# A recurrent layer with a gated coupling network: U and V double buffered over three tiles, first layers by three products

## The chip, the cores and the metric

The kernel runs on the 8 cores of one Trainium2 chip. Each core computes one of the 8 batch entries, with the same program and no exchange between cores. The metric is the device time of the slowest core, in microseconds: the median of three runs before is 817.28 (817.07 to 818.23).

## The reference

Input x has the shape (8, 4096, 1024), all of it float32. Cut to what matters:

```python
xn = layernorm(x)                                   # over the 1024 features
# s: recurrence over time, a linear layer, and a depthwise convolution of 5 taps
S_t = a * S_(t-1) + (1 - a) * xn_t
s = S @ W.T + b + conv5(xn) + conv_b
# g: three cycles of a coupling network
gf = global_net(mean over time of xn)               # one number per batch entry
out = xn
for _ in range(3):
    h = gelu(out @ w1 + b1)                         # 1024 -> 1024
    h = gelu(h @ w2 + b2)                           # 1024 -> 512
    h = gelu(h @ w3 + b3)                           # 512 -> 256
    tf = sigmoid(h @ w4 + b4)                       # 256 -> 1
    coupling = 0.1 + range * (0.7 * gf + 0.3 * tf - 0.5) * 2
    out = out + coupling * twist(out)               # [p_r, -p_i, -o_r, o_i] of quarters of the features
y = x + s * silu(out)
```

The coupling is one number per time step, and twist only swaps and negates quarters. So `out` of each cycle is alpha * xn + beta * twist(xn), and the first layer of each cycle is alpha * U + beta * V with U = xn @ w1 and V = twist(xn) @ w1. U and V are computed once per tile.

## The kernel before, in words

Time lies in the free dimension: a tile is 256 time steps, with the 1024 features as 8 chunks of 128 partitions. There are 16 tiles (k = 0 to 15). Matmuls are 128 x 128 weights on 256 columns, bf16 into PSUM, whose 8 banks hold 512 columns of float32 each.

The start loads x in its other layout (x_n, 16 blocks of 1 MB, into a ring of seven buffers that serve other ends later). VectorE takes mean and variance (`stats`, L565), Pool the inverse root (L339), VectorE transposes them (`spread`, L586), Pool writes them to scr_stats in HBM. PE sums x_n with those weights (`z_sum`, L786). The sum goes through the global network (L898 to L927) and gives c0col and c1col (L758, L759), without which VectorE can't make a coupling (`coupling`, L642). U and V of tile 0, with layers 2 to 4 of its first cycle, are done inside the start.

For each tile the work is this:
- `mean_spread` on SyncE's queue fills xn[k % 3] with minus the mean, `add_x` on Pool's queue adds x_t to it by DMA, `normalise` (VectorE, L591) multiplies by the inverse root, `cast_x` (ScalarE, L410) makes the bf16 copy xnb, `halo` (Pool, L359) the edges for the convolution.
- `u_net` and `v_net` (PE, L810, L820): 64 matmuls each. V needs negated weights, w1n. ScalarE takes GELU of U for cycle 1 (`gelu_u`, L418) and copies U and V to SBUF (`keep_uv`, L424), of which there is one buffer each.
- cycle c: `layer2`, `layer3`, `layer4` (32, 8 and 2 matmuls), with GELU after each on ScalarE (`gelu2`, `gelu3`) and a tanh (`tanh_k`). VectorE makes alpha and beta and from these the next first layer `pre` in four parts of 512 columns (`cycle1`, `cycle2`), and ScalarE its GELU (`gelu_pre`, L434).
- `scan` (VectorE, L604) is the recurrence, `cast_scan` (ScalarE) its bf16 copy svb; `attention` (PE, L862) is the linear layer and the convolution, 8 x (8 + 5) matmuls; ScalarE copies it from PSUM with the bias (`evict`, L459).
- `rotate` (VectorE, L697) makes the last cycle's output in Zb, ScalarE takes Silu into Gb (`tanh_out`, L469), which needs another function table than GELU; `finish` (VectorE, L716) multiplies Gb by the attention, Pool's queue adds x by DMA (`add_residual`), SyncE's queue stores y_t.

Every engine works through its own list in order, written out by hand: L761 to L776 for VectorE, L505 to L548 for ScalarE, L929 to L958 for PE. The software pipeline spans two tiles: in iteration k PE does attention(k) around cycle 1's layers of tile k, then U and V of tile k+1, then cycle 2's layers of tile k beside cycle 0's of tile k+1. PSUM banks are handed out by the list of `place` calls (L69 to L109); a group waits until the holder before it is emptied (`emptied`, L251).

Of the kernel before, what the change touches and what calls it, by code (L numbers as in the profile page):

```python
# [38 lines left out]

def build_nc():  # L40
# [28 lines left out]
    for j in range(4):  # L69
        place(("u", 0, j), (2 * j) % 6)  # L70
        place(("v", 0, j), (2 * j + 1) % 6)
    place(("l2", 0, 0, 0), 2)
    place(("l2", 0, 0, 1), 3)
    place(("l3", 0, 0), 4)
    place(("l4", 0, 0), 5)
    place("gz", 4)
    place("g1", 5)
    place("g2", 6)
    place("g3", 7)
    for k in range(NT):  # L80
# [24 lines left out]
        if k + 1 < NT:
            place(("l3", k + 1, 0), 5)
        place(("l4", k, 2), 6)
        if k + 1 < NT:
            place(("l4", k + 1, 0), 7)  # L109

    with ExitStack() as ctx:
# [10 lines left out]
        w1n = sb("w1n", [P, 4, D], BF16)  # L122
# [39 lines left out]
        pre = sb("pre", [P, 4, 2, TT], F32)  # L162
        tk = [sb(f"tk{i}", [P, TT], F32) for i in range(3)]
# [14 lines left out]
        ring = [xn[2], sv_[0], Gb, Zb, xr[0], xr[1], sv_[1]]  # L178
        NR = len(ring)
# [4 lines left out]
        def bl(t):  # L184
            return t[:].rearrange("p (b f) -> p b f", b=2)
# [9 lines left out]
        s_rl = [sem(f"s_rl{i}") for i in range(7)]  # L195
# [18 lines left out]
        s_w1n = sem("s_w1n")  # L214
# [21 lines left out]
        s_uv = sem("s_uv")  # L236
        s_h1 = [sem(f"s_h1_{i}") for i in range(3)]
# [6 lines left out]
        s_ev = sem("s_ev")  # L244
# [6 lines left out]
        def emptied(key):  # L251
# [21 lines left out]
        def _(sync):  # L273
# [745 lines left out]
```

## Time and profile before

| | before |
|---|---|
| median of three runs | 817.28 us |
| the profiled execution, its own time | 818.89 us |
| its span (slowest core, core 3) | 817.3 us |
| spans of the other cores | 810.9 to 814.3 us |
| PE busy | 685.0 us, 84% (6060 matmuls) |
| VectorE busy | 584.5 us, 72% |
| ScalarE busy | 534.8 us, 65% |
| Pool busy | 96.2 us, 12% |
| DMA | 103 GB/s over the span |

The span runs from the first to the last instruction of a core; the device time holds 1.6 us more. Busy times are those of the instructions, and the matmuls' ends are modelled, so they overlap a little. In the timelines a row merges neighbours of one line and operation: start, duration from the first start to the last end, engine, line, output and inputs, count, and in brackets how long the engine was idle before and who ended that.

### The profile page before, as it was taken

What the parts mean: (1) busy time and instruction counts of PE and PEld (TensorE: products, weight loads), DVE (VectorE), ACT (ScalarE), POOL (GpSimd) and SP (SyncE); (2) the same over time, 40 slices, a digit from 0 to 9 for tenths busy, and PEclk for the clock granted to TensorE, in tenths of its full rate; (3) what the DMA queues carried; (4) which work ended last, traced back from release to release, by engine and by line L of the source; (5) the groups of instructions that cost most, each with busy time, mean ns of one, the idle gap of its engine ahead of it and who ended that gap; (6) DMA issues with size and microseconds to landing.
All of it is one profiled execution on the core that took longest, in us unless ns stands there. A gap on an engine that the chain in (4) does not pass through costs nothing.

```text
span 817.3 us, 16816 instructions; the slowest of 8 cores (810.9 to 817.3 us)
## 1 busy us (share of the span) xinstructions
PE 685.0 (84%) x6060; PEld 572.9 (70%) x6060; DVE 584.5 (72%) x902; ACT 534.8 (65%) x1066; POOL 96.2 (12%) x149
## 2 busy tenths in 40 slices
PE   0139555999999999999999999999999999999540
PEld 0117133888888888888888888888888888888420
DVE  0369745818787878787878787878787878786851
ACT  0004103558787878787878787878787878787621
POOL 1026530000101010101010101010101010100000
PEclk9969865999999999999999999999999999999865
DMA  8997874002545454544354444444544444413044
GB/s 147 229 294 232 258 219 116 2 1 60 96 126 97 123 97 123 99 126 96 123 98 124 96 124 97 128 94 123 98 130 91 128 93 130 92 53 78 27 103 103
DMA packets 28352, 95.52 MB, mean 117 GB/s; under 512 B 2800, under 2 KB 17136, under 8 KB 19184
## 3 DMA queue, kind: packets, MB, share of 16 engines
q0 software_dynamic: 5936, 36.21, 25.1%
q1 hardware_dynamic: 22336, 58.25, 21.7%
q8 instruction: 50, 0.82, 0.4%
q14 instruction: 30, 0.25, 0.1%
HBM read 67.68 MB, written 16.81 MB: 103 GB/s over the span
## 4 chain that ended last, share of the span: by engine, by line
PE 68%; ACT 9%; DVE 8%; DMA 6%; issue 5%; POOL 1%; ACTq 0%; SPq 0%; DVEq 0%; POOLq 0%
PE pb L840 20%; PE pb L870 14%; PE pb L816 9%; PE pb L828 9%; PE pb L873 9%; DMA Zb<-x_n 6%; PE pb L850 5%; DVE bnst L570 4%; ACT h L438 2%; ACT h L421 2%; PE pb L858 1%; ACT Gb L473 1%; ACT h L451 1%; ACT L421 1%; POOL stat L339 1%
## 5 line engine op out<-in xcount | busy, mean ns | idle before, releaser
L840 PE MATMUL pb<-h,w2b 128*128 128x256 bf16 x1536 | 182.5, 278 | 18.3 <-ACT h L438 16.5
L840 PEld LDWEIGHTS pb<-h,w2b 128*128 128x128 bf16 x1536 | 151.3, 99 | 44.1 <-issue 24.8
L438 ACT ACTIVATE h<-pre,svec_s 128x256 bf16<-128x256 f32 x256 | 116.1, 522 | 47.1 <-DVE pre L661 45.2
L870 PE MATMUL pb<-svb,wtsb 128*128 128x256 bf16 x1024 | 132.7, 272 | 1.0
L816 PE MATMUL pb<-xnb,w1b 128*128 128x256 bf16 x1024 | 124.7, 274 | 0.0
L643 DVE TENSOR_SCALAR tk<-tk,c1col,c0col 128x256 f32<-128x256 f32 x48 | 19.8, 412 | 135.0 <-ACT tk L456 134.8
L816 PEld LDWEIGHTS pb<-xnb,w1b 128*128 128x128 bf16 x1024 | 99.8, 98 | 15.2 <-issue 1.0
L870 PEld LDWEIGHTS pb<-svb,wtsb 128*128 128x128 bf16 x1024 | 99.0, 98 | 15.1 <-issue 3.6
L445 ACT ACTIVATE h<-pb,svec_s 128x256 bf16<-128x256 f32 x192 | 78.7, 471 | 40.5 <-PE pb L840 38.6
L873 PE MATMUL pb<-xnb,diag 128*128 128x256 bf16 x640 | 91.0, 272 | 0.0
L828 PE MATMUL pb<-xnb,w1b 128*128 128x256 bf16 x512 | 87.3, 272 | 0.0
L610 DVE TENSOR_TENSOR_SCAN scanb<-a_s,carry,xn 128x256 f32<-128x256 f32 x128 | 83.9, 729 | 0.0
L828 PE MATMUL pb<-xnb,w1n 128*128 128x256 bf16 x512 | 76.9, 271 | 0.0
L421 ACT ACTIVATE h<-pb,svec_s 128x256 bf16<-128x256 f32 x128 | 55.5, 504 | 24.5 <-PE pb L816 24.3
L465 ACT ACTIVATE sret<-pb,bsum 128x256 f32<-128x256 f32 x128 | 53.3, 467 | 26.9 <-PE pb L873 26.9
L873 PEld LDWEIGHTS pb<-xnb,diag 128*128 128x128 bf16 x640 | 62.3, 97 | 7.7
L451 ACT ACTIVATE h<-pb,svec_s 128x256 bf16<-128x256 f32 x96 | 40.2, 470 | 28.3 <-PE pb L850 27.8
L412 ACT ACTIVATE xnb<-xn 128x2048 bf16<-128x2048 f32 x16 | 30.5, 1909 | 38.9 <-DVE xn L602 38.9
L828 PEld LDWEIGHTS pb<-xnb,w1b 128*128 128x128 bf16 x512 | 49.7, 97 | 6.9
L828 PEld LDWEIGHTS pb<-xnb,w1n 128*128 128x128 bf16 x512 | 49.6, 97 | 6.7
L850 PE MATMUL pb<-h,w3b 128*128 128x256 bf16 x384 | 50.0, 272 | 2.6 <-ACT h L445 2.6
L376 POOL DMA_DIRECT2D xn<-x_t x14 | 12.1, 866 | 332.4 <-DMA xn<-MR 332.4
(111 smaller groups left out, 930.3 us busy)
## 6 DMA issues: line engine op xcount, KB each, us to landing
xr<-x_t POOLq DMA_DIRECT2D x16, 1024.0 KB, 8.8
y_t<-xr SPq DMA_DIRECT2D x16, 1024.0 KB, 4.7
xn<-MR SPq DMA_DIRECT2D x14, 1024.0 KB, 5.0
xn<-x_t POOLq DMA_DIRECT2D x14, 1024.0 KB, 8.8
sret<-x_n SPq DMA_DIRECT2D x5, 1024.0 KB, 28.0
xr<-x_n SPq DMA_DIRECT2D x4, 1024.0 KB, 29.7
MR<-scr_stats SPq DMA_DIRECT2D x14, 256.0 KB, 6.1
xn<-x_n SPq DMA_DIRECT2D x3, 1024.0 KB, 21.1
```

Of the source, the lines that this page charges most:

```text
L421: act.activation(out=h1[1][:, 2 * j + m, :], in_=bank[:, m * TT:(m + 1) * TT], func=AF.Gelu, bias=svec[:, SV_B1 + 2 * j + m:SV_B1 + 2 * j ...
L438: act.activation(out=h1[0][:, 2 * j + m, :], in_=pre[:, n % 4, m, :], func=AF.Gelu, bias=svec[:, SV_B1 + 2 * j + m:SV_B1 + 2 * j + m + 1]) ...
L445: act.activation(out=h2[c == 0][:, e, :], in_=bank[:, m * TT:(m + 1) * TT], func=AF.Gelu, bias=svec[:, SV_B2 + e:SV_B2 + e + 1]).then_inc( ...
L451: act.activation(out=h3[c == 0][:, m, :], in_=bank[:, m * TT:(m + 1) * TT], func=AF.Gelu, bias=svec[:, SV_B3 + m:SV_B3 + m + 1]).then_inc( ...
L465: a = act.activation(out=ct(sv_[k % 2])[:, e, :], in_=bank[:, m * TT:(m + 1) * TT], func=AF.Identity, bias=bsum[:, e:e + 1])
L610: s = dve.tensor_tensor_scan(out=scanb[:, c, :], data0=a_s[:, c:c + 1].broadcast_to([P, TT]), data1=ct(xn[k % 3])[:, c, :], initial=carry[ ...
L816: i = pe.matmul(out=bank[:, m * TT:(m + 1) * TT], lhsT=w1b[:, cc, e], rhs=x[:, cc, 2:TT + 2], start=(cc == 0), stop=(cc == NCH - 1))
L828: i = pe.matmul(out=bank[:, m * TT:(m + 1) * TT], lhsT=w, rhs=x[:, cc, 2:TT + 2], start=(n == 0), stop=(n == NCH - 1))
L840: i = pe.matmul(out=bank[:, m * TT:(m + 1) * TT], lhsT=w2b[:, cc, e * P:(e + 1) * P], rhs=h1[c == 0][:, cc, :], start=(cc == 0), stop=(cc ...
L850: i = pe.matmul(out=bank[:, m * TT:(m + 1) * TT], lhsT=w3b[:, cc, m * P:(m + 1) * P], rhs=h2[c == 0][:, cc, :], start=(cc == 0), stop=(cc ...
L870: pe.matmul(out=o, lhsT=wtsb[:, c, e * P:(e + 1) * P], rhs=svb[:, c, :], start=(c == 0), stop=False)
L873: i = pe.matmul(out=o, lhsT=diag[:, e * 5 + t, :], rhs=xnb[k % 2][:, e, t:t + TT], start=False, stop=(t == 4))
```

## The change

- **Pipeline.** U, V, h1, h2, tk0 and svb are double buffered, xnb threefold, so that the work spans three tiles: in iteration k stand attention of tile k-1, cycle 2's layers of tile k, cycle 1's of tile k+1, cycle 0's of tiles k+1 and k+2, and U and V of tile k+2. The lists of all engines are written anew. VectorE's is cycle2(k), finish(k-1), normalise and xdiff(k+2), cycle1(k+1), rotate(k), scan(k+1).
- **First layers by three products.** The features are reordered on the host (ORDER), so that twist pairs chunks 0, 1, 4, 5 with 2, 3, 6, 7. VectorE makes the difference xdf and the sum xsm of these halves (`xdiff`) and once the sum of weights w1s. PE computes a shared product (4 matmuls per output chunk), ScalarE writes its negative into V's bank (`seed_v`), and U and V are accumulated onto the shared product and onto that seed, 4 matmuls per chunk each.
- **Attention from PSUM.** `evict` is gone; `finish` on VectorE adds the bias and multiplies by the gate, 8 operations that read PSUM directly, in place in Z, which is also Silu's input and output, and the buffer that x is added to and y stored from.
- **cycle1 and cycle2** work on 1024 columns at once (two parts instead of four), both products ahead of both sums. rotate's four sums become two.
- **Start.** Weights are laid out in chunks of 1024 columns on the host; the load of w1 is issued after the second x_n block has landed. The ring has six or four buffers and a list of its own; z_sum stands between U and V of tiles 0 and 1, which are both done in the start. `scale_w` moves from VectorE to ScalarE and behind the global network, with two buffers for four loads; Pool's 40 selects for `diag` move behind the statistics; scan(0) moves behind cycle1(0).

The core of the diff, in the order ScalarE (`seed_v`, `gate`, the list), VectorE (`xdiff`, `finish`, the list), PE (the list), SyncE (from the loads of w_ret_t, of which 2 and 3 wait for scale_w(0) and scale_w(1)):

```diff
+            def seed_v(k, j):
+                bank = filled(("s", k, j))
+                vb, _, before = slot[("v", k, j)]
+                act.wait_ge(*(done(before) if k == 0 and j < 2 else emptied(before)))
+                act.activation(out=pb[vb][:], in_=bank[:], func=AF.Copy, scale=-1.0).then_inc(s_ns, 1)
...
+            def gate(k):
                 act.wait_ge(s_out3, k + 1)
-                if k >= 1:
-                    act.wait_ge(s_fin, k)
-                act.activation(out=Gb[:], in_=Zb[:], func=AF.Silu).then_inc(s_tg, 1)
+                act.activation(out=Z[k % 2][:], in_=Z[k % 2][:], func=AF.Silu).then_inc(s_tg, 1)
...
+            for k in range(NT):
+                if k + 1 < NT:
+                    gelu3(k + 1, 0)
+                    tanh_k(k + 1, 0)
+                gelu_pre(k, 2, 0)
+                gelu_pre(k, 2, 1)
+                gelu2(k, 2, 0)
+                if k + 2 < NT:
+                    cast_x(k + 2)
+                gelu2(k, 2, 1)
+                if k + 2 < NT:
+                    seed_v(k + 2, 0)
+                gelu3(k, 2)
+                if k + 2 < NT:
+                    seed_v(k + 2, 1)
+                tanh_k(k, 2)
+                if k + 2 < NT:
+                    take_u(k + 2, 0)
+                    take_v(k + 2, 0)
+                    take_u(k + 2, 1)
+                    take_v(k + 2, 1)
+                    seed_v(k + 2, 2)
+                    seed_v(k + 2, 3)
+                if k + 1 < NT:
+                    gelu_pre(k + 1, 1, 0)
+                    gelu_pre(k + 1, 1, 1)
+                    gelu2(k + 1, 1, 0)
+                    gelu2(k + 1, 1, 1)
+                if k + 2 < NT:
+                    take_u(k + 2, 2)
+                    take_v(k + 2, 2)
+                if k + 1 < NT:
+                    gelu3(k + 1, 1)
+                if k + 2 < NT:
+                    take_u(k + 2, 3)
+                    take_v(k + 2, 3)
+                if k + 1 < NT:
+                    tanh_k(k + 1, 1)
+                gate(k)
+                if k + 2 < NT:
+                    gelu2(k + 2, 0, 0)
+                    gelu2(k + 2, 0, 1)
                 if k + 1 < NT:
                     cast_scan(k + 1)
...
+            def xdiff(k):
+                dve.wait_ge(s_xn, k + 1)
+                if k >= 1:
+                    dve.wait_ge(*done(("v", k - 1, 3)))
+                x = sides(xn[k % 3])
+                dve.tensor_sub(out=xdf[:].rearrange("p (g i) t -> p g (i t)", g=2), in0=x[:, :, 1, :],
+                               in1=x[:, :, 0, :])
+                dve.tensor_add(out=xsm[:].rearrange("p (g i) t -> p g (i t)", g=2), in0=x[:, :, 1, :],
+                               in1=x[:, :, 0, :]).then_inc(s_xd, 1)
...
             def finish(k):
                 dve.wait_ge(s_tg, k + 1)
-                dve.wait_ge(s_ev, 4 * k + 4)
-                if k >= 2:
-                    dve.wait_ge(s_out[k % 2], 16 * (k // 2))
-                dve.tensor_mul(out=xr[k % 2][:], in0=Gb[:], in1=sv_[k % 2][:]).then_inc(s_fin, 1)
+                z = Z[k % 2]
+                for d in range(4):
+                    b, before, _ = slot[("a", k, d)]
+                    dve.wait_ge(s_full[b], before + 1)
+                    for m in (0, 1):
+                        e = 2 * d + m
+                        i = dve.scalar_tensor_tensor(out=z[:, e, :], in0=pb[b][:, m * TT:(m + 1) * TT],
+                                                     scalar=bsum[:, e:e + 1], in1=z[:, e, :],
+                                                     op0=ALU.add, op1=ALU.mult)
+                    i.then_inc(s_fa, 1)
...
+            cycle1(0)
+            scan(0)
             for k in range(NT):
-                cycle1(k)
-                if k >= 1:
-                    rotate(k - 1)
-                else:
-                    for i in range(4):
-                        scale_w(i)
                 cycle2(k)
-                if k + 1 < NT:
-                    scan(k + 1)
-                if k + 2 < NT:
-                    normalise(k + 2)
                 if k >= 1:
                     finish(k - 1)
-            rotate(NT - 1)
+                if k + 2 < NT:
+                    normalise(k + 2)
+                    xdiff(k + 2)
+                if k + 1 < NT:
+                    cycle1(k + 1)
+                rotate(k)
+                if k + 1 < NT:
+                    scan(k + 1)
             finish(NT - 1)
...
             for k in range(NT):
                 if k >= 1:
-                    for e in range(6):
-                        attention(k, e)
-                layer2(k, 1)
+                    for e in (0, 1, 2):
+                        attention(k - 1, e)
+                if k + 1 < NT:
+                    layer3(k + 1, 0)
                 if k >= 1:
-                    attention(k, 6)
-                layer3(k, 1)
+                    attention(k - 1, 3)
+                    attention(k - 1, 4)
+                if k + 1 < NT:
+                    layer4(k + 1, 0)
                 if k >= 1:
-                    attention(k, 7)
-                layer4(k, 1)
...
+                    for e in (5, 6, 7):
+                        attention(k - 1, e)
                 layer2(k, 2)
-                if k + 1 < NT:
-                    layer2(k + 1, 0)
+                if k + 2 < NT:
+                    shared(k + 2, 0)
                 layer3(k, 2)
-                if k + 1 < NT:
-                    layer3(k + 1, 0)
+                if k + 2 < NT:
+                    shared(k + 2, 1)
                 layer4(k, 2)
-                if k + 1 < NT:
-                    layer4(k + 1, 0)
+                if k + 2 < NT:
+                    for j in (0, 1):
+                        u_net(k + 2, j)
+                        v_net(k + 2, j)
+                    shared(k + 2, 2)
+                    shared(k + 2, 3)
+                if k + 1 < NT:
+                    layer2(k + 1, 1)
+                if k + 2 < NT:
+                    u_net(k + 2, 2)
+                    v_net(k + 2, 2)
+                if k + 1 < NT:
+                    layer3(k + 1, 1)
+                if k + 2 < NT:
+                    u_net(k + 2, 3)
+                    v_net(k + 2, 3)
+                if k + 1 < NT:
+                    layer4(k + 1, 1)
+                if k + 2 < NT:
+                    layer2(k + 2, 0)
+            for e in range(8):
+                attention(NT - 1, e)
...
+            w_load(0)
+            w_load(1)
+            mr_load(2)
+            sync.wait_ge(s_z, 13)
+            mean_spread(2)
+            w_load(2)
+            w_load(3)
             for k in range(NT + 1):
...
+                if k + 3 < NT:
+                    mr_load(k + 3)
                 if k >= 1:
                     sync.wait_ge(s_xa[(k - 1) % 2], 16 * ((k - 1) // 2 + 1))
-                    sync.dma_start(out=yt[k - 1], in_=xr[(k - 1) % 2][:]).then_inc(s_out[(k - 1) % 2], 16)
+                    sync.dma_start(out=yt[k - 1], in_=flat(Z[(k - 1) % 2])).then_inc(s_out[(k - 1) % 2], 16)
+                if k + 3 < NT:
+                    sync.wait_ge(s_out3, k + 1)
+                    mean_spread(k + 3)
```

## Rows read from the trace of the kernel before

**Rows 1.** The page's first line.

```profile
span 817.3 us, 16816 instructions; the slowest of 8 cores (810.9 to 817.3 us)
```

**Rows 2.** Busy time by stretch, 400 to 480: PE, PEld, DVE, ACT, POOL, clock, DMA.

```profile
400.00:480.00 80.00, 78.64 (x704) 67.91 (x703) 64.53 (x93) 65.38 (x130) 7.97 (x8) 1.00 0.47 113
```

**Rows 3.** Timeline of one steady tile, PE: start, us, engine, line, operation.

```profile
399.83 0.27 PE L858 MATMUL pb<-h,w4b 128*128 128x256 bf16 x1
399.94 1.92 PE L816 MATMUL pb<-xnb,w1b 128*128 128x256 bf16 x16
...
430.46 1.04 PE L870 MATMUL pb<-svb,wtsb 128*128 128x256 bf16 x8
...
433.30 3.66 PE L840 MATMUL pb<-h,w2b 128*128 128x256 bf16 x32
...
440.73 1.92 PE L816 MATMUL pb<-xnb,w1b 128*128 128x256 bf16 x16
```

**Rows 4.** Timeline of the same tile, ACT.

```profile
401.20 1.28 ACT L473 ACT_TABLE_LOAD   x1
...
407.25 0.59 ACT L428 ACTIVATE Us<-pb 128x512 f32<-128x512 f32 x1
407.72 0.60 ACT L431 ACTIVATE Vs<-pb 128x512 f32<-128x512 f32 x1
...
430.72 0.84 ACT L465 ACTIVATE sret<-pb,bsum 128x256 f32<-128x256 f32 x2 [0.26 <-PE pb L873]
431.45 1.70 ACT L438 ACTIVATE h<-pre,svec_s 128x256 bf16<-128x256 f32 x4
...
434.29 1.91 ACT L412 ACTIVATE xnb<-xn 128x2048 bf16<-128x2048 f32 x1
```

**Rows 5.** Timeline of the same tile, DVE.

```profile
401.29 0.41 DVE L643 TENSOR_SCALAR tk<-tk,c1col,c0col 128x256 f32<-128x256 f32 x1 [1.87 <-ACT tk L456]
...
403.14 0.69 DVE L681 TENSOR_TENSOR pre<-ab,Us 128x512 f32<-128x512 f32 x1 [0.17 <-DVE ab L675]
...
410.37 5.24 DVE L610 TENSOR_TENSOR_SCAN scanb<-a_s,carry,xn 128x256 f32<-128x256 f32 x8
...
433.11 2.29 DVE L705 TENSOR_TENSOR Zb<-kt,xn 128x2048 f32<-128x2048 f32 x1
```

**Rows 6.** Timeline of the start, DVE and ACT.

```profile
23.15 2.47 DVE L570 BATCH_NORM_STATS2 bnst<-xn 128x6 f32<-128x512 f32 x4 [16.05 <-DMA xn<-x_n]
...
108.37 2.45 DVE L570 BATCH_NORM_STATS2 bnst<-sret 128x6 f32<-128x512 f32 x4
...
126.47 0.15 DVE L759 TENSOR_SCALAR c1col<-srb 128x1 f32<-128x1 f32 x1
...
142.61 0.47 ACT L456 ACTIVATE tk<-pb,half_b 128x256 f32<-128x256 f32 x1 [0.51 <-PE pb L858]
```

**Rows 7.** Three stretches of 1.5 us; the last three columns are clock, DMA share, GB/s.

```profile
65.00:66.50 1.50, 1.50 (x16) 1.32 (x15) 1.50 (x4) 0.34 (x2) 1.50 (x8) 1.00 1.03 317
...
78.50:80.00 1.50, 0.64 (x7) 0.52 (x6) 1.29 (x7) 0.81 (x2) 0.00 (x0) 1.00 0.00 0
...
786.50:788.00 1.50, 0.58 (x3) 0.19 (x2) 0.00 (x0) 0.85 (x3) 0.00 (x0) 1.00 1.00 208
```

**Rows 8.** Timeline of the tail, all engines.

```profile
776.13 0.59 PE L840 MATMUL pb<-h,w2b 128*128 128x256 bf16 x2 [8.93 <-ACT h L438]
...
777.41 1.71 ACT L438 ACTIVATE h<-pre,svec_s 128x256 bf16<-128x256 f32 x4 [0.63 <-DVE pre L688]
...
779.26 5.39 PE L840 MATMUL pb<-h,w2b 128*128 128x256 bf16 x26 [0.21 <-ACT h L438]
...
801.49 2.29 DVE L721 TENSOR_TENSOR xr<-Gb,sret 128x2048 f32<-128x2048 f32 x1 [3.58 <-ACT Gb L473]
```

**Rows 9.** The page's DMA issues: KB each, median us from issue to landing.

```profile
xr<-x_t POOLq DMA_DIRECT2D x16, 1024.0 KB, 8.8
...
xn<-MR SPq DMA_DIRECT2D x14, 1024.0 KB, 5.0
```

More of the change, by code:

```diff
@@ new lines, in _ @@
+            gelu2(1, 0, 1)
+            gelu_pre(0, 1, 0)
+            gelu_pre(0, 1, 1)
+            gelu2(0, 1, 0)
+            gelu2(0, 1, 1)
+            gelu3(0, 1)
+            tanh_k(0, 1)
+            for i in range(4):
+                scale_w(i)
+            cast_scan(0)
+            for k in range(NT):
+                if k + 1 < NT:
[39 more added lines that the diff above has]
+                    gelu2(k + 2, 0, 1)
@@ L658, in add @@
[L658 to L668 removed]
+                settle(coupling(0, k))
+                U, V = Us[k % 2], Vs[k % 2]
@@ new lines, in cycle1 @@
+                for h in (0, 1):
+                    n = 4 * k + h
+                    dve.wait_ge(s_uv, 4 * k + 2 * h + 2)
+                    if k >= 1:
+                        dve.wait_ge(s_h1[2], 8 * (k - 1) + 4 * h + 4)
+                    dve.tensor_mul(out=pre[:, n % 2, :, :], in0=four(tk0[k % 2][:]),
+                                   in1=V[:, 4 * h:4 * h + 4, :]).then_inc(s_pm, 1)
+                for h in (0, 1):
+                    finish_pre(4 * k + h, U[:, 4 * h:4 * h + 4, :])
@@ L691, in cycle2 @@
-                mul(0)
-                for j in range(4):
-                    if j + 1 < 4:
-                        mul(j + 1)
-                    add(j)
+                U, V = Us[k % 2], Vs[k % 2]
+                for h in (0, 1):
+                    n = 4 * k + 2 + h
+                    dve.wait_ge(s_h1[1], 8 * k + 4 * h + 4)
+                    dve.tensor_mul(out=pre[:, n % 2, :, :], in0=four(al2), in1=U[:, 4 * h:4 * h + 4, :])
+                    dve.tensor_mul(out=V[:, 4 * h:4 * h + 4, :], in0=four(be2),
+                                   in1=V[:, 4 * h:4 * h + 4, :]).then_inc(s_pm, 1)
@@ L808, in spread, with shared @@
                 m.then_inc(s_sp, 1)
+            def shared(k, j):
+                bank, full = empty(("s", k, j))
+                if j == 0:
+                    pe.wait_ge(s_cast, k + 1)
+                for m in (0, 1):
+                    e = slice((2 * j + m) * P, (2 * j + m + 1) * P)
+                    for n, cc in enumerate((0, 1, 4, 5)):
+                        i = pe.matmul(out=bank[:, m * TT:(m + 1) * TT], lhsT=w1s[:, n, e],
+                                      rhs=xnb[k % 3][:, cc, 2:TT + 2], start=(m == 0 and n == 0), stop=(n == 3), skip_group_check=(m == 1))
+                i.then_inc(full, 1)
@@ L895, in _ @@
             layer4(0, 0)
-            for i in range(4, NT):
-                z_sum(i)
+            z_sum(8)
+            z_sum(9)
+            shared(1, 0)
+            shared(1, 1)
+            z_sum(10)
+            z_sum(11)
+            for j in (0, 1):
+                u_net(1, j)
+                v_net(1, j)
+            z_sum(12)
+            z_sum(13)
+            shared(1, 2)
+            shared(1, 3)
+            for j in (2, 3):
+                u_net(1, j)
+                v_net(1, j)
+            z_sum(14)
+            z_sum(15)
             bank, full = empty("gz")
```

596 lines of the change are left out of this document (293 added, 303 removed).

## The prediction

> **What bounds the kernel now.** I read the span and the stretches first [rows 1, 2], then the timelines of one tile, engine by engine, then start and tail. An 80 us stretch of the middle shows PE busy 78.6, DVE 64.5, ACT 65.4, and the clock granted whole, 2.4 GHz [rows 2]. The reader should see that the margin is thin: some 81% for each of the other two. A tile repeats every 40.79 us (first-layer matmuls start at 399.94 and at 440.73) [rows 3]. Less the 0.27 of the last one, 16 first-layer matmuls follow each other at (1.92 - 0.27) / 15 = 0.110 us, 32 of layer 2 at (3.66 - 0.27) / 31 = 0.1093 [rows 3]. A tile has 358 matmuls: 128 x 0.110 + 230 x 0.1093 = 39.2, so 1.6 us are waits. PE sets the middle. Start and end don't belong to it: the per-tile work waits for c1col, ready at 126.6 [rows 6], and in the tail PE stands for 8.9 us at once [rows 8].
>
> **Matmuls removed.** U and V by three products: 8 x 4 shared, 8 x 4 for U, 8 x 4 for V, 96 in place of 128. The tile has 326, 96 x 0.110 + 230 x 0.1093 = 35.7 us, 3.5 less. The extra work is off PE:
> - ScalarE gains four seeds of 512 columns (pace 0.47, as the copy of U to that of V, 407.25 to 407.72) and loses eight evictions (two in 0.84, so a pace of 0.37) [rows 4]: 1.9 - 3.0 = -1.1 us.
> - VectorE: twelve operations of 512 elements take (410.37 - 403.14) / 12 = 0.60 each, one of 2048 takes 2.29, 2.21 less the overlap of 0.08 that the small ones show [rows 5]. On that line 1024 elements cost 1.14 and 256 cost 0.34. xdiff adds 2 x 1.14. finish becomes 8 operations of 256 that read PSUM, for one of 2.2; no row has such an operation, so I take 0.37, near the 0.34, with bounds 0.30 and 0.50: 3.0 us. Total: cycle2 1.85 (401.29 to 403.14) + 6 x 1.14 = 8.7, finish 3.0, normalise 2.2, xdiff 2.3, cycle1 0.6 + 4 x 1.14 = 5.1, rotate 2.2 + 2 x 2.21 + 2 x 1.14 = 8.9, scan 5.24 + 0.3 [rows 5]: 35.7 us. That is as much as PE, so three in-order queues must interlock well to reach 36.
>
> **Walk through one steady tile.** Time 0 is the end of the eight attention groups in iteration k. Signals cost 0.26 from PE's next issue to ACT (430.46 to 430.72 [rows 3, 4]) and 0.14 from ACT's end to PE (779.12 to 779.26 [rows 8]); between ACT and DVE I take 0.1.
> 1. layer2(k,2) runs 0 to 3.5. Its GELU inputs were made under the attention: tanh after layer4(k+1,0) is 4.3 us earlier, and 0.26 + 0.37 + 3.3 (eight GELUs at 0.40: four take 1.70) fits. No wait, 0.4 to spare; lost cover costs what exceeds it.
> 2. shared(k+2,0) needs cast_x(k+2). ScalarE has it behind gelu2(k,2,0), ready for it at 2.75, but it also needs normalise(k+2), which VectorE queues behind finish(k-1), and finish now reads the last attention bank from PSUM, full only at 0.26. So finish ends at 1.0, normalise at 3.3, cast_x (1.91 [rows 4]) at 5.3, PE goes on at 5.45: a wait of 1.95. If finish and normalise were free it would be 1.3.
> 3. layer4(k,2) waits 0.25 for gelu3, behind shared(k+2,1).
> 4. u, v, u, v, shared, shared fill 8.55 to 13.85. Then PE has layer2(k+1,1), whose input is eight GELUs of `pre` that stand in ScalarE's queue behind seed_v(k+2,3), and this seed needs the shared product that PE has just issued. 13.85 + 0.26 + seed 0.47 + 7 x 0.403 + 0.52 + 0.13 = 18.05 [rows 4]. Only 6 matmuls (0.66) fit in: a wait of 3.55. Before, the GELUs of cycle 1 lay beside attention. cycle1 itself is ready by 10.5, so VectorE isn't the cause.
> 5. 26 matmuls to 20.9, then 16 + 8 + 16 + 2 + 32 and the attention and layers of the next iteration, 114, without a further wait (gelu2(k+2,0) is done 0.5 before its use; it stands behind the Silu, as long as the cast of its size, and two table loads of 1.28 [rows 4]).
> Sum: 35.7 + 1.95 + 0.25 + 3.55 = 41.45 us. VectorE's chain in it: cycle2 waits for tanh(k+1,1) at 27.0, finish stands idle for the attention banks until 41.45; from there 23.9 us of work end at 25, 2 before the next tanh. The DMAs: mean_spread(k+3) follows rotate(k), ending 19.5; with 0.6 + 5.0 + 0.9 + 8.8 for issues and landings [rows 9] it gives 35, needed at 42.5. They are hidden with 7 to spare, also SP's y_t store, which now stands ahead of mean_spread: finish + 0.4 + 8.8 is 10.5, before 19.5. Pool's halo(k+1) stands ahead of add_x(k+3) and waits for normalise at 3.3, long before.
> So the matmuls removed (3.5) are more than eaten by waits (5.75 for 1.6): +0.66 per tile. Bounds: 41.0 (finish free, seeds quick) to 42.0 (0.50 per PSUM operation, longer seeds).
>
> **Start.** Before, the first statistics wait until 23.15, since weights and x_n share the queues [rows 6]. w1 is now issued behind two x_n blocks. Until the last x_n block lands, 16.8 MB of x_n, 2.1 of x_t and 9.4 of weights (as f32) must be read. At 320 GB/s (317 in a full row [rows 7]) that is 88 us, plus 4 before the first bytes and some 6 for ring waits (before, the DMAs stood still around 79, with 0 GB/s [rows 7]): 98. From the last block's statistics (108.37) to c1col ready (126.62) it was 18.3 [rows 6]; with that, c1col is ready at 117. Bounds 109 (no gap) and 126.6 (no gain). VectorE's scan(0) and scale_w, and Pool's 40 selects for diag, leave the statistics chain; weight_sums (4096 bf16 columns, at most 4.4 at the f32 pace) and xdiff(0), xdiff(1) (2.3 each) join it. I cost both at nothing, since between the statistics VectorE waits for blocks to land; if the chain became the bound, they would cost 9.
> **Entry.** From c1col: tanh(0,1) after about 16 us, as before (143.08 - 126.62 = 16.5 [rows 6]); then scale_w, now on ScalarE, 8 of 1024 columns at about 1.0 (between 0.47 at 512 and 1.9 at 2048 [rows 4]), whose second half waits for loads issued only when the first half frees Z: 12 us; cast_scan 1.9, gelu3, layer4, tanh 2.1, eight GELUs 3.3. Time 0 of k=0 is c1col + 35, that of k=1 76.45. A load of 1 MB landed in 5.0 to 8.8 us [rows 9]; I took 5.5: 0 to +4.
> **Tail.** From time 0 of k=13: attention ends 41.5, tanh(14,2) 49, tanh(15,1) 59, scan(15) holds VectorE until 63.5 (rotate 9 and scan 5.5 after tanh(14,2)), cycle2(15) until 72, its eight GELUs, a table load, layers 2 to 4 and tanh until 84, rotate 93, table and Silu 96.3, finish 99.3, then the 13.5 us from the end of the last product to the end of the span (803.78 to 817.3 [rows 1, 8]): 112.8.
> **Sum.** 117 + 76.45 + 12 x 41.45 + 112.8 = 803.7 us of span. The profiled execution took 818.89 for a span of 817.3, and the median is 817.28, 1.6 below that execution. So the median to expect is the span's number, 804. Against before: start -9.6, thirteen periods +8.6, entry and tail together about -12.6, as the before kernel ran 690.7 from c1col and this one 686.7.
>
> **Rivals.**
> - *PE's pace.* If my order of queues has more slack than I see, the tile takes 35.7 plus the old 1.5, 37.2, and the time is 803.7 - 13 x 4.2 = 749. For it: VectorE and ScalarE fit below 36. Against: two waits are in the written order of all three queues. The Trainium skill ("Perfetto Trace Analysis", Identifying the Most-Contended Engine) says to optimize that engine first; by its rule this case should win. 0.10.
> - *Slower: the clock falls in the 3.55 us wait.* After 8.93 us with nothing PE came back at half level: 26 matmuls took 5.39 instead of 3.0 [rows 8]. In 786.5 to 788, with three matmuls, the clock stayed whole [rows 7]. The new wait has six matmuls in 4.2 us, nearer to the second. Price 2.4 to 2.55 per tile, 14 tiles: up to 839. From 6 tiles on, it is slower than before. The Trainium skill ("TensorE: Matmul & The Clock Gate", HAM oscillation) describes just this, waits between bursts that halve the clock each time. 0.16.
> - *No earlier start*: 813. The loads may not go quicker in the new order. 0.12.
> - *More waits than I walked* (VectorE has 1 to 2 us to spare before rotate and cycle2): at +1.0 more per tile, 818 or above. 0.12.
> - That three products don't save matmuls is excluded by the count.
>
> **How the numbers follow.** The forecast has 0.50, with its own range 793 to 815 (start -8 to +9.6, tile -0.45 to +0.55, entry +4). What a measurement can tell from no change is 0.2%, 815.6 to 818.9. Faster: forecast 0.45, PE's pace 0.10, no earlier start 0.07, clock in few tiles 0.03: 0.65, from which I take 0.05 for cases not thought of: 0.60. Same: 0.09. Slower: 0.31. The range leaves out PE's pace and the worst of the clock: 784 to 834.
>
> **What would show it.** Right: first-layer groups 41.2 to 41.8 apart; PE idle 3 to 4 us ahead of layer2(k+1,1), released by ScalarE's GELU of `pre`; 1.5 to 2.2 us ahead of shared(k+2,0), released by the cast; c1col ready near 117; VectorE idle within finish, for PE. Wrong: a period near 37 (waits not there), a granted clock under full in the middle (second rival), the DVE never idle (VectorE the bound), c1col at 126.

## The result and the profile after

| | before | after |
|---|---|---|
| median, on one chip | 817.75 us | 828.38 us (827.35 to 828.91) |
| ratio, 95% interval | | 1.0128 [1.0111, 1.0146] |
| profiled execution, span of its slowest core | 817.3 us | 827.0 us (core 2) |
| PE busy | 685.0 us, 6060 matmuls | 654.3 us, 5552 matmuls |
| VectorE busy | 584.5 us | 619.8 us |

The change makes the kernel 1.3% slower, where the forecast was 804 us, faster. The time is near that of the rival *the clock falls in the 3.55 us wait*, and inside the range. Some executions of any of these kernels run some per cent longer, with one die at a lower granted clock; the times and ratios here are those of the others.

First the page's line of the span and one of its groups, then the stretch of 400 to 480 (PE, PEld, DVE, ACT, POOL, clock, DMA share, GB/s), which answer to [rows 1, 2]:

```profile
span 827.0 us, 15626 instructions; the slowest of 8 cores (815.5 to 827.0 us)
...
L919 PE MATMUL pb<-h,w2b 128*128 128x256 bf16 x1536 | 216.2, 301 | 48.7 <-ACT h L488 48.7
...
L886 PE MATMUL pb<-xnb,w1s 128*128 128x256 bf16 x512 | 65.5, 276 | 25.5 <-ACT xnb L451 25.5
```

```profile
400.00:480.00 80.00, 70.81 (x579) 57.70 (x578) 66.64 (x82) 56.79 (x112) 5.25 (x7) 0.91 0.39 99
```

The clock is the news. It was granted whole in this stretch before [rows 2], and is at 0.91 of it now. The second row shows layer 2 (L919) waiting 48.7 us for ScalarE's GELU of `pre` (L488), the third the shared product waiting 25.5 us for the cast of x (L451): 14 times 1.8.

The timeline of PE in one tile, core 2, which answers to [rows 3]:

```profile
410.85 3.66 PE L919 MATMUL pb<-h,w2b 128*128 128x256 bf16 x32
416.40 1.04 PE L886 MATMUL pb<-xnb,w1s 128*128 128x256 bf16 x8 [1.89 <-ACT xnb L451]
...
423.12 1.92 PE L886 MATMUL pb<-xnb,w1s 128*128 128x256 bf16 x16
427.02 0.52 PE L919 MATMUL pb<-h,w2b 128*128 128x256 bf16 x2 [1.98 <-ACT h L488]
427.81 0.58 PE L919 MATMUL pb<-h,w2b 128*128 128x256 bf16 x2 [0.28 <-ACT h L488]
428.61 0.58 PE L919 MATMUL pb<-h,w2b 128*128 128x256 bf16 x2 [0.22 <-ACT h L488]
429.41 5.19 PE L919 MATMUL pb<-h,w2b 128*128 128x256 bf16 x26 [0.22 <-ACT h L488]
```

Both waits of the walk are there, with their sizes and releasers. But PE comes out of the second one at a lower clock: two matmuls take 0.52 to 0.58 (0.38 in a tile without a fall), and the 26 behind them 5.19 in place of 3.00. The same group in five tiles on end, by the same timeline:

```profile
214.14 3.00 PE L919 MATMUL pb<-h,w2b 128*128 128x256 bf16 x26 [0.42 <-ACT h L488]
...
249.78 1.92 PE L886 MATMUL pb<-xnb,w1s 128*128 128x256 bf16 x16
253.38 0.38 PE L919 MATMUL pb<-h,w2b 128*128 128x256 bf16 x2 [1.68 <-ACT h L488]
...
255.78 4.67 PE L919 MATMUL pb<-h,w2b 128*128 128x256 bf16 x26 [0.42 <-ACT h L488]
...
299.09 5.50 PE L919 MATMUL pb<-h,w2b 128*128 128x256 bf16 x26 [0.22 <-ACT h L488]
...
343.22 3.95 PE L919 MATMUL pb<-h,w2b 128*128 128x256 bf16 x26 [0.21 <-ACT h L488]
...
385.81 4.67 PE L919 MATMUL pb<-h,w2b 128*128 128x256 bf16 x26 [0.42 <-ACT h L488]
```

Where a tile keeps its clock, the next one follows 41.64 us later (214.14 to 255.78), as walked; after a group of 5.50 it is 44.13. Over the twelve groups from 214.14 to 688.35 the excess above 3.00 is 18.1 us, 1.5 per tile, and only two of the twelve have none. The tile shown first has the longer wait, 1.98 us ahead of the first pair; in the other eleven it is 1.68 or 1.69, as in the row of 253.38. All eight cores show the same with other shares: of their 112 groups (k = 0 to 13) 80 fall, 8 to 12 of 14 on a core. Where records of a group are missing, the start of the matmuls behind it tells: 2.83 us after the group's start with the clock whole.

ScalarE ahead of that group, and VectorE in the same tile, which answer to [rows 4, 5]:

```profile
425.48 0.58 ACT L464 ACTIVATE pb<-pb 128x512 f32<-128x512 f32 x1 [0.59 <-PE pb L886]
425.98 3.29 ACT L488 ACTIVATE h<-pre,svec_s 128x256 bf16<-128x256 f32 x8
```

```profile
405.03 1.65 DVE L789 SCALAR_TENSOR_TENSOR Z<-pb,bsum,Z 128x256 f32<-128x256 f32 x4
408.28 0.88 DVE L789 SCALAR_TENSOR_TENSOR Z<-pb,bsum,Z 128x256 f32<-128x256 f32 x2 [1.60 <-PE pb L958]
411.12 0.88 DVE L789 SCALAR_TENSOR_TENSOR Z<-pb,bsum,Z 128x256 f32<-128x256 f32 x2 [1.96 <-PE pb L958]
411.92 2.28 DVE L672 TENSOR_TENSOR xn<-xn,MR 128x2048 f32<-128x2048 f32 x1
```

The last seed (L464) waits for the product that PE has just issued, and the eight GELUs stand behind it. `finish` (L789) stands idle for the attention banks, and `normalise` (L672) behind it. In the start, c1col comes 12.0 us before that of [rows 6]:

```profile
114.50 0.14 DVE L828 TENSOR_SCALAR c1col<-srb 128x1 f32<-128x1 f32 x1
```

### The profile page after: what moved, and what is told of

The parts are those of the page before. It is cut to its first block, busy times and chain, and to the rows that moved or that the text cites. A ratio compares the mean times of both kernels' runs of the same rounds, so it can differ in the third digit from the quotient of the medians.

```text
span 827.0 us, 15626 instructions; the slowest of 8 cores (815.5 to 827.0 us)
## 1 busy us (share of the span) xinstructions
PE 654.3 (79%) x5552; PEld 530.0 (64%) x5552; DVE 619.8 (75%) x846; ACT 531.2 (64%) x1010; POOL 87.7 (11%) x149
## 4 chain that ended last, share of the span: by engine, by line
PE 60%; ACT 12%; DVE 11%; DMA 9%; issue 5%; POOL 1%; ACTq 0%; DVEq 0%; SPq 0%; POOLq 0%
PE pb L919 16%; PE pb L954 12%; PE pb L958 7%; ACT h L488 7%; PE pb L897 6%; PE pb L886 6%; PE pb L907 6%; DMA w1b<-cn_w 5%; PE pb L930 5%; DVE xn L672 3%; ACT xnb L451 3%; DVE bnst L640 2%; PE pb L939 2%; DMA Us<-x_n 1%; DVE Z L789 1%
## 5 line engine op out<-in xcount | busy, mean ns | idle before, releaser
L919 PE MATMUL pb<-h,w2b 128*128 128x256 bf16 x1536 | 216.2, 301 | 48.7 <-ACT h L488 48.7
L919 PEld LDWEIGHTS pb<-h,w2b 128*128 128x128 bf16 x1536 | 159.2, 107 | 100.7 <-issue 70.7
L495 ACT ACTIVATE h<-pb,svec_s 128x256 bf16<-128x256 f32 x192 | 78.8, 471 | 107.4 <-PE pb L919 107.2
L488 ACT ACTIVATE h<-pre,svec_s 128x256 bf16<-128x256 f32 x256 | 105.2, 496 | 0.0
L789 DVE SCALAR_TENSOR_TENSOR Z<-pb,bsum,Z 128x256 f32<-128x256 f32 x128 | 54.1, 476 | 53.0 <-PE pb L958 49.5
L886 PE MATMUL pb<-xnb,w1s 128*128 128x256 bf16 x512 | 65.5, 276 | 25.5 <-ACT xnb L451 25.5
L464 ACT ACTIVATE pb<-pb 128x512 f32<-128x512 f32 x64 | 37.2, 582 | 57.7 <-PE pb L886 56.1
L886 PEld LDWEIGHTS pb<-xnb,w1s 128*128 128x128 bf16 x512 | 48.9, 99 | 37.5 <-issue 29.7
L897 PE MATMUL pb<-xdf,w1b 128*128 128x256 bf16 x512 | 67.0, 274 | 0.2
L907 PE MATMUL pb<-xsm,w1b 128*128 128x256 bf16 x512 | 66.4, 273 | 0.0
L469 ACT ACTIVATE h<-pb,svec_s 128x256 bf16<-128x256 f32 x128 | 53.7, 471 | 13.2 <-PE pb L897 12.3
L897 PEld LDWEIGHTS pb<-xdf,w1b 128*128 128x128 bf16 x512 | 49.2, 98 | 9.2 <-issue 2.2
L907 PEld LDWEIGHTS pb<-xsm,w1b 128*128 128x128 bf16 x512 | 50.1, 98 | 5.8
L451 ACT ACTIVATE xnb<-xn 128x2048 bf16<-128x2048 f32 x16 | 30.5, 1909 | 27.4 <-DVE xn L672 27.4
```

Source lines behind the costliest of these rows:

```text
L451: act.activation(out=xnb[k % 3][:, :, 2:TT + 2], in_=ct(xn[k % 3]), func=AF.Copy).then_inc(s_cast, 1)
L488: act.activation(out=h1[k % 2][:, e, :], in_=pre[:, n % 2, m, :], func=AF.Gelu, bias=svec[:, SV_B1 + e:SV_B1 + e + 1]).then_inc(s_h1[c], 1)
L495: act.activation(out=h2[k % 2][:, e, :], in_=bank[:, m * TT:(m + 1) * TT], func=AF.Gelu, bias=svec[:, SV_B2 + e:SV_B2 + e + 1]).then_inc(s ...
L789: i = dve.scalar_tensor_tensor(out=z[:, e, :], in0=pb[b][:, m * TT:(m + 1) * TT], scalar=bsum[:, e:e + 1], in1=z[:, e, :], op0=ALU.add, op ...
L886: i = pe.matmul(out=bank[:, m * TT:(m + 1) * TT], lhsT=w1s[:, n, e], rhs=xnb[k % 3][:, cc, 2:TT + 2], start=(m == 0 and n == 0), stop=(n = ...
L897: i = pe.matmul(out=bank[:, m * TT:(m + 1) * TT], lhsT=w1b[:, cc, e], rhs=xdf[:, n, :], start=False, stop=(n == 3), skip_group_check=True)
```

## The experiments

Each is a few lines against the changed kernel, and all but `e5` and `e9` keep its arithmetic. Ratios are against the kernel before, on the same chip. "The group" is the 26 matmuls of layer2(k+1,1).

**Filling the wait.** Filler in three variants (two sizes, two places), matmuls whose result nobody reads. First 16 of them in the wait (`e1`):

```diff
+            def fill(k, n):
+                pe.wait_ge(*emptied(("l4", k, 2)))
+                for _ in range(n):
+                    pe.matmul(out=pb[7][:, 0:TT], lhsT=w1s[:, 0, 0:P], rhs=w1s[:, 1, 0:TT], start=True, stop=True)
...
                     shared(k + 2, 3)
+                    fill(k, 16)
```

> The changed kernel with 16 matmuls of 256 columns more per tile, between shared(k+2,3) and layer2(k+1,1), into the idle bank 7 and read by nobody: TensorE works for 1.8 us of the 3.6 us in which it waited, and the wait itself ends at the same time. Theory (the clock falls because of this wait, and that is what separates 828 from the forecast 804): the 26-matmul groups of layer2(k+1,1) all take 3.0 us, none 4 to 5.5, the first-layer groups stand 41.6 us apart throughout, and the total is 808 to 811 although TensorE does more work. Rival (the clock is a by-product; the waits themselves, or VectorE and the queues, set the period of 43.3): the total stays at 828 or rises by up to 14 x 1.8 = 25 us if the filler isn't covered.

Measured: 810.1 us, ratio 0.9909 [0.9892, 0.9926]. 224 matmuls more make the kernel 18 us quicker than the changed one. The timeline of PE, core 3:

```profile
415.15 1.93 PE L886 MATMUL pb<-xnb,w1s 128*128 128x256 bf16 x16
416.92 1.91 PE L966 MATMUL pb<-w1s 128*128 128x256 bf16 x16
419.05 0.38 PE L919 MATMUL pb<-h,w2b 128*128 128x256 bf16 x2 [0.22 <-ACT h L488]
...
421.44 3.00 PE L919 MATMUL pb<-h,w2b 128*128 128x256 bf16 x26 [0.42 <-ACT h L488]
```

The group takes 3.00 in each of 14 tiles, 41.72 us apart. Over all eight cores one group of 112 falls (core 4):

```profile
414.36 4.67 PE L919 MATMUL pb<-h,w2b 128*128 128x256 bf16 x26 [0.42 <-ACT h L488]
```

The rival (waits alone) is out.

The control (`e7`) has `fill(k, 16)` behind layer2(k+1,1):

> The control to the run with 16 filler matmuls in the wait: the same 16 matmuls a tile, into the same bank and read by nobody, but right behind layer2(k+1,1), so that the wait of 3.6 us stays empty. Theory (it is where TensorE works that counts, not how much): the clock falls as in the changed kernel, the 26-matmul groups take 4 to 5.5 us in most tiles, and the filler adds 14 x 1.76 = 25 us where later waits don't absorb it (layer3 and layer4 behind it have none to give): 845 to 855. Rival (more matmuls per tile keep the clock up wherever they stand): 26-matmul groups of 3.0 us, 808 + 25 = 833 at most.

Measured: 856.3 us, ratio 1.0486 [1.0462, 1.0510]. One tile of core 4:

```profile
436.69 0.38 PE L919 MATMUL pb<-h,w2b 128*128 128x256 bf16 x2 [1.96 <-ACT h L488]
437.48 0.39 PE L919 MATMUL pb<-h,w2b 128*128 128x256 bf16 x2 [0.42 <-ACT h L488]
438.28 0.59 PE L919 MATMUL pb<-h,w2b 128*128 128x256 bf16 x2 [0.41 <-ACT h L488]
439.08 5.65 PE L919 MATMUL pb<-h,w2b 128*128 128x256 bf16 x26 [0.21 <-ACT h L488]
```

The same work in another place, and 46 us between them. From 213 to 756 every group that the trace holds is at 4.06 to 5.71, 45.03 us per tile; over eight cores 108 of 112 fall. The total is 1 us above the range expected.

Half the filler (`e8`), `fill(k, 8)` ahead of layer2(k+1,1):

> Half the filler in the wait: 8 matmuls (0.88 us), read by nobody, between shared(k+2,3) and layer2(k+1,1), which leaves 2.7 us of the 3.6. The period without any fall is 41.7 us and the total 810. If 2.7 us are short enough: 26-matmul groups of 3.0 us throughout and 808 to 811. If the fall needs only a wait of about this length: 4 to 5.5 us in a part of the tiles, and between 812 and 828. My expectation: falls in some tiles, 815.

Measured: 818.1 us, ratio 1.0018 [1.0006, 1.0030]. Two tiles of core 0:

```profile
383.23 4.67 PE L919 MATMUL pb<-h,w2b 128*128 128x256 bf16 x26 [0.42 <-ACT h L488]
...
426.82 3.00 PE L919 MATMUL pb<-h,w2b 128*128 128x256 bf16 x26 [0.42 <-ACT h L488]
```

Five of the 13 groups seen whole from 171.59 on fall, all at 4.67; the others are at 3.00. Over eight cores 44 of 112 fall, and the total is 3 us above the 815 expected. So this wait lies between the two, and a fall is no longer certain in any tile.

**Orders.** Real work in place of filler (`e2`):

```diff
                     shared(k + 2, 3)
+                    u_net(k + 2, 2)
+                    v_net(k + 2, 2)
                 if k + 1 < NT:
                     layer2(k + 1, 1)
-                if k + 2 < NT:
-                    u_net(k + 2, 2)
-                    v_net(k + 2, 2)
```

> The changed kernel with TensorE's order of one step changed: u_net and v_net (k+2, 2), 16 matmuls, run ahead of layer2(k+1,1) and no longer behind it. Nothing is added or removed. Clock theory: 1.8 us of the 3.6 us wait are filled with useful work, the clock stays at its upper level, all 26-matmul groups take 3.0; layer3(k+1,1) now follows layer2 directly and waits about 1.2 us for its GELU, so the period falls from 43.3 to about 41.1 and the total to about 799 to 803. Rival (the clock is harmless, only the length of waits counts): the period falls by 1.8 - 1.2 = 0.6 us, total about 820. A third: the new, shorter waits are cold all the same: 820 with 26-matmul groups of 4 to 5.5 us left.

Measured: 800.7 us, ratio 0.9799 [0.9780, 0.9818]. All groups of k = 0 to 13 are at 3.00, 41.02 us apart (core 7):

```profile
417.82 3.00 PE L919 MATMUL pb<-h,w2b 128*128 128x256 bf16 x26 [0.42 <-ACT h L488]
...
458.81 3.00 PE L919 MATMUL pb<-h,w2b 128*128 128x256 bf16 x26 [0.42 <-ACT h L488]
```

The seeds moved behind the GELUs that they held up, on ScalarE alone (`e10`):

```diff
-                    seed_v(k + 2, 2)
-                    seed_v(k + 2, 3)
                 if k + 1 < NT:
                     gelu_pre(k + 1, 1, 0)
                     gelu_pre(k + 1, 1, 1)
+                if k + 2 < NT:
+                    seed_v(k + 2, 2)
+                    seed_v(k + 2, 3)
```

> The changed kernel with one step of ScalarE's list moved: the eight GELUs of pre (k+1,1) stand ahead of seed_v(k+2,2) and seed_v(k+2,3) and no longer behind them. Theory (the seeds' place makes the wait of 3.6 us): the GELUs start 1.4 us earlier, at the end of the evictions of V's chunk 1, the wait ahead of layer2(k+1,1) is 2.1 us, the clock falls in few tiles or none, the seeds are ready 2 us ahead of their use; period about 40.2 and total 788 to 792. Rival (what stands ahead of the seeds, the evictions of U and V, sets the wait; the clock falls all the same): 805 to 812 with 26-matmul groups of 4 to 5.5 us.

Measured: 793.2 us, ratio 0.9696 [0.9668, 0.9723]. The timeline of PE, core 6:

```profile
406.11 1.93 PE L888 MATMUL pb<-xnb,w1s 128*128 128x256 bf16 x16
408.25 0.38 PE L921 MATMUL pb<-h,w2b 128*128 128x256 bf16 x2 [0.21 <-ACT h L488]
...
410.63 3.00 PE L921 MATMUL pb<-h,w2b 128*128 128x256 bf16 x26 [0.42 <-ACT h L488]
...
450.79 3.00 PE L921 MATMUL pb<-h,w2b 128*128 128x256 bf16 x26 [0.42 <-ACT h L488]
```

The idle stretches shrink to 0.21 and three of 0.41 or 0.42. Counted as in the prediction, from the last product's issue to the group and less six matmuls (406.11 + 16 x 0.11 to 410.63, less 0.66), the wait is 2.1, as expected. All groups from 209.81 to 691.92 are at 3.00 and stand 40.18 apart; on core 1 one group falls (523.61, 4.67). The total is 1 us above what was expected. Two operations of ScalarE moved are worth 35 us, 3.0 of 43.19 per tile, about half for the wait (41.64 - 40.18) and half for the clock.

The other wait taken away alone, normalise and xdiff ahead of finish, and cast_x ahead of gelu2(k,2,0) (`e3`):

> The changed kernel with the wait ahead of shared(k+2,0) taken away and the one ahead of layer2(k+1,1) kept: VectorE does normalise(k+2) and xdiff(k+2) ahead of finish(k-1), and ScalarE does cast_x(k+2) ahead of gelu2(k,2,0). Theory (two separate losses per tile, a wait of 1.9 us here, and the lower clock after the other wait): the 1.9 us ahead of shared(k+2,0) are gone, the 26-matmul groups still take 4 to 5.5 us in most tiles, period 41.4, total about 828 - 14 x 1.9 = 801. Rival A (the wait of 1.9 us helps to bring the clock down): the 26-matmul groups take 3.0 in all tiles, the period is 39.7 and the total about 782. Rival B (VectorE's loop sets the period, the waits only show it): under 5 us of change, 823 to 828.

Measured: 800.7 us, ratio 0.9797 [0.9779, 0.9815]. The page's groups and two rows of the timeline, core 3:

```profile
L919 PE MATMUL pb<-h,w2b 128*128 128x256 bf16 x1536 | 215.2, 300 | 49.3 <-ACT h L488 49.3
...
L886 PE MATMUL pb<-xnb,w1s 128*128 128x256 bf16 x512 | 65.6, 277 | 1.0 <-ACT xnb L451 1.0
```

```profile
459.66 4.13 PE L919 MATMUL pb<-h,w2b 128*128 128x256 bf16 x26 [0.22 <-ACT h L488]
...
500.64 4.12 PE L919 MATMUL pb<-h,w2b 128*128 128x256 bf16 x26 [0.22 <-ACT h L488]
```

The 25.5 us ahead of the shared product are 1.0 now, the wait ahead of layer 2 is as before, and the groups fall in every tile (4.09 to 4.67), on each of the eight cores. Two separate losses, as the theory had it. But the same wait brings the clock down in 112 of 112 groups here and in 80 of 112 in the changed kernel, though PE stands idle less here. So this wait alone doesn't set how often it falls; what else does wasn't tested.

`e2` and `e3` at once (`e4`):

> Both changes of order at once: u_net and v_net (k+2, 2) ahead of layer2(k+1,1), and normalise, xdiff and the cast of x ahead of finish and gelu2(k,2,0). Theory (the two losses add, since TensorE still sets the period of 39.1 us while VectorE's 36.6 us of work fit in): no wait ahead of shared(k+2,0), the clock whole, 801 - 14 x 1.9 = 774 us. Rival (VectorE or ScalarE becomes the bound in between): over 785.

Measured: 775.2 us, ratio 0.9494 [0.9478, 0.9510]; 39.11 us per tile. The two add up: 53 us, for 28 and 28 alone.

**Are the three products worth anything?** First in the changed order. U and V are again 8 full products per chunk, without seeds and xdiff (`e5`):

```diff
-                    for n, cc in enumerate((0, 1, 4, 5)):
-                        i = pe.matmul(out=bank[:, m * TT:(m + 1) * TT], lhsT=w1b[:, cc, e], rhs=xsm[:, n, :],
+                    parts = [(w1b[:, 0, e], 2), (w1b[:, 1, e], 3), (w1b[:, 4, e], 6), (w1b[:, 5, e], 7),
+                             (w1s[:, 0, e], 0), (w1s[:, 1, e], 1), (w1s[:, 2, e], 4), (w1s[:, 3, e], 5)]
```

> The changed kernel with its pipeline, buffers and order kept and the three products alone undone: U by 8 and V by 8 full products per chunk as in the kernel before (V with negated halves of w1 for the second group), no seeds on ScalarE, no xdiff on VectorE; 358 matmuls of a tile in place of 326. Theory (the products save 3.5 us of matmuls but their seeds stand ahead of eight GELUs and make TensorE wait 1.8 us longer, which is what brings the clock down): the wait ahead of layer2(k+1,1) shrinks from 3.6 to about 1.8 us, the clock stays whole, the period is 39.2 + 1.95 + 0.25 + 1.8 = 43.2, and the total about 828: the three products are worth nothing as placed. Rival A (the clock isn't tied to that wait): the 26-matmul groups still take 4 to 5.5 us and the total is 845 to 850. Rival B (the rest of the change is worth more than walked, and seeds and xdiff cost more than they save): under 815.

Measured: 833.7 us, ratio 1.0200 [1.0185, 1.0215], 6 us above the 828 expected. Two rows of core 5:

```profile
427.75 0.38 PE L908 MATMUL pb<-h,w2b 128*128 128x256 bf16 x2
...
430.14 3.00 PE L908 MATMUL pb<-h,w2b 128*128 128x256 bf16 x26 [0.42 <-ACT h L488]
```

No idle time is left ahead of the first pair. Groups at 3.00 in every tile, 43.33 us apart, 5.3 us slower than with the products. 32 matmuls of each of 14 tiles, 3.5 us of PE's work, were worth 5.3 / 14 = 0.4 us: without the seeds the waits are 43.33 - 39.2 = 4.1 us in place of 5.9, and no clock is lost, which takes back 1.8 and 1.5. `e10` has the order of this run with the seeds put behind the GELUs, and takes 793.2: between these two the products are worth 40 us.

Then the kernel with all three queues in another order (`e6`), and the three products undone in that (`e9`):

> The changed kernel with all three queues of a tile put into another order, nothing added or left out: the early normalise as in the run before; on TensorE the whole of U and V of chunks 2 and 3, which need nothing new, ahead of layer2(k+1,1), layer2(k+2,0) right behind it, then layer3(k+1,1), one attention group, layer4(k+1,1); ScalarE's list follows this order, cast_scan(k) after gelu3(k+1,0). TensorE's work is 35.7 us a tile, VectorE's 36.6. Theory (the waits are made by the written order, not by the three products): period 36.6 to 37.5, VectorE hardly idle in the middle, clock whole, total 745 to 765. Rival (queues interlock elsewhere): no better than the two changes of order alone, 774 or more.

> The three products undone in the reordered kernel: as there in every order, but with 16 full products per chunk, no seeds and no xdiff, so 358 matmuls of a tile and 34.3 us of VectorE's work. Theory (the three products are worth their 3.5 us only where another engine can keep up; in the reordered kernel VectorE's 36.6 us are the bound): TensorE's 39.2 us become the bound, period 39.3 to 39.8, total 748 + 13 x 2.2 = 777, so the three products are worth 25 to 35 us there and nothing to 6 us in the changed kernel's order. Rival (order alone brings everything): 750 to 755.

Measured: 748.2 us, ratio 0.9166 [0.9146, 0.9187], with the products, and 782.0 us, ratio 0.9575 [0.9550, 0.9600], without. The stretch of 400 to 480 with them and without:

```profile
400.00:480.00 80.00, 78.14 (x701) 67.29 (x699) 74.68 (x95) 69.71 (x130) 7.04 (x9) 1.00 0.50 119
```

```profile
400.00:480.00 80.00, 79.53 (x720) 69.45 (x718) 65.29 (x85) 61.64 (x118) 6.60 (x8) 1.00 0.44 105
```

With the products a tile takes 37.83 us (layer2 at 198.85 and twelve tiles later at 652.86), longer than the 36.6 to 37.5 expected. VectorE is busy 74.68 of 80 us and PE 78.14, so the rows don't show which of the two is the bound. Without the products PE is busy 79.53, one tile every 39.96, where 39.3 to 39.8 was expected, and the total is 5 us above the 777 expected. Here the products are worth 34 us. The reordered kernel is the best of all: 8% under the kernel before and 80 us under the changed one, with no instruction added or left out. The core of its PE list:

```diff
                     shared(k + 2, 3)
+                    for j in (2, 3):
+                        u_net(k + 2, j)
+                        v_net(k + 2, j)
                 if k + 1 < NT:
                     layer2(k + 1, 1)
...
+                    layer2(k + 2, 0)
                 if k + 1 < NT:
                     layer3(k + 1, 1)
+                attention(k, 0)
```

## Why the prediction was wrong

The sum, term by term, on core 2. Time 0 of a tile is the start of layer2(k,2):

| term | predicted | measured |
|---|---|---|
| c1col ready | 117 | 114.5 |
| from there to time 0 of k=1 | 76.45 | 195.87 - 114.50 = 81.4 |
| twelve tiles | 12 x 41.45 = 497.4 | 714.15 - 195.87 = 518.3 |
| tail | 112.8 | 827.0 - 714.15 = 112.9 |
| sum | 803.7 | 827.0 |

**The step that failed** is the choice between the forecast and the second rival: I held that the clock would stay whole in the wait of 3.55 us, since it lay "nearer to the second" of two rows of [rows 7, 8], the one of three matmuls in 1.5 us with the clock whole. That put 0.16 on what happened. Those two rows were 8.93 us with nothing and 1.5 us with a little; a wait of 3.55 with six matmuls lies between, and a whole clock in a short stretch said little. The kernel before shows one just as whole right behind it, with no matmul at all:

```profile
788.00:791.00 3.00, 0.00 (x0) 0.00 (x0) 2.12 (x6) 0.47 (x1) 0.00 (x0) 1.00 0.45 139
```

The runs now fill the gap, counted over eight cores. 3.6 us empty but for the six: 80 of 112 groups fall. 8 matmuls more: 44 of 112. 16 more: 1 of 112. The sum had no term for the clock in the tile; it measured 1.5 us. Of the 20.9 us by which the twelve tiles exceed the forecast, 18.1 are the groups' excess, and 2.3 are 41.64 for 41.45.

- **Matmuls removed**: right, 5552 counted; 32 fewer per tile.
- **The walk**: right in both large waits. It had 1.95 ahead of shared(k+2,0) and 3.55 ahead of layer2(k+1,1), with their releasers; the rows show 1.89, and, counted as in the prediction (249.78 + 16 x 0.11 to 255.78, less 0.66), 3.6. `e10` and `e3` show that the orders named as causes are the causes. `finish` runs at (1.65 - 0.88) / 2 = 0.39 per operation, 0.37 taken.
- **The rival's price**: too high. 2.4 to 2.55 in each of 14 tiles was written; groups show 0 to 2.5, 1.5 in the mean. At 839 it was an upper end, and 828 came.
- **Start**: c1col 2.5 us earlier than said on this core, by two errors that offset each other. The last block's statistics begin at 99.88, not 98, and c1col is ready 14.8 us after that, not 18.3. What shortened that chain wasn't tested.
- **Entry**: 81.4 for 76.45; the groups at 152.74 (5.29) and 170.83 (4.66) hold 3.95 of the 4.9. The clock again.
- **Tail**: 0.1 off, though it holds two groups above 3.00 (732.51 at 3.86, 767.55 at 5.08), so its hit is luck. From time 0 of k=13, cycle2(15) ends at 73.6 (72 written); tanh(15,2) at 84.1 (84), so the stretch between the two was 1.5 shorter; finish ends at 100.1 (99.3), and what is behind it takes 12.7 (13.5).
- **PE's pace** (749) was refuted for this order, but the reordered kernel runs at 748, with 37.83 per tile where that rival had 37.2, so the near match of the totals is in part luck. The Trainium skill ("Perfetto Trace Analysis", Identifying the Most-Contended Engine) says to optimize the most contended engine first. Taking 3.5 us a tile off it gave 0.4 in the changed order, 3.2 there with the seeds moved (43.33 - 40.18) and 2.1 in the reordered kernel (39.96 - 37.83), so the trace agrees once the order is mended.

Where the gain went: a tile went from 40.79 to 43.19 us. 3.5 fewer of matmuls, waits of 41.64 - 35.7 = 5.9 in place of 1.6, and 1.5 for the clock: +2.3. Thirteen tiles of +2.4 are 31 us, of which the early start gave back 12.0 and entry and tail 9.5 (from c1col to the end less thirteen tiles, 712.4 - 561.5 = 150.9, was 690.7 - 530.3 = 160.4). That leaves the 9.7 by which the spans differ; the medians differ by 10.6. The Trainium skill ("TensorE: Matmul & The Clock Gate", HAM oscillation) tells of waits between bursts that throttle the engine in each round, and of an order of the loop that keeps it busy as the remedy. The trace agrees on the rounds in `e3` (112 of 112) and in part in the changed kernel (80 of 112), and on the remedy in `e2`, with all groups at 3.00 and 27.7 us gained.

What stays open: why cores with one program and one order of work differ in how many groups fall (spans of 815.5 to 827.0 in one execution), and why one tile falls and the next, with the same wait, doesn't, while in `e3` every tile does.

## What to carry to other kernels

When an edit takes work off the bounding engine, walk one period of every queue first: an operation put ahead of others in an in-order queue (here a 0.58 us seed ahead of eight GELUs) can cost more than it saves, and moving it cost nothing here. Where the walk leaves TensorE a wait like this one in each tile (3.6 us with six matmuls in it), put the lower clock behind it into the sum, and move independent work into it even if nothing gets shorter; filler matmuls in the wait are the quick test. Judge a saving in arithmetic again after the order is mended: the same three products were worth 5 us in one order and 34 or 40 us in two mended ones.

## What the runs showed that I had not expected

- A fall isn't all or nothing. In the changed kernel groups take 3.00, 3.95, 4.67, 5.44 or 5.50 us with the same 1.68 or 1.69 us ahead of the first pair, in `e8` (core 0) only 3.00 or 4.67, and in `e3` (core 3) 4.09 to 4.67 in each tile. In `e8` the pairs just ahead of a group of 4.67 still took 0.38, so the clock fell after PE had gone back to work. And on none of its eight cores does it fall in two tiles on end, though the wait is the same from tile to tile (0.81 us, once 1.09, ahead of the first pair on core 0).
- Pairs of matmuls every 0.8 us, with 0.42 us idle between them, kept the clock whole in all but one group of `e1` and one of `e10`, and in all seen of `e5`; behind 1.96 us of nothing they didn't (the row of 436.69).
- Adding 224 matmuls to 5552 made a kernel 18 us faster.
